# Sigmoid through tanh, GpSimd powers for the query norms, other orders of transfers, bias products and score products in a fused attention and mixture-of-experts layer

**Profile.** How to read it: one execution, slowest core, us unless ns; L and a number is a source line. 1 busy time by engine, 2 the same in 40 slices (tenths; PEclk the granted TensorE clock), 3 DMA queues, 4 the chain that set the end, 5 groups by cost and what they waited for, 6 DMA issues and landing times.

```text
span 69.1 us, 1697 instructions; the slowest of 8 cores (65.6 to 69.1 us)
## 1 busy us (share of the span) xinstructions
PE 60.0 (87%) x654; PEld 47.1 (68%) x658; DVE 44.3 (64%) x135; ACT 34.2 (49%) x89; POOL 11.6 (17%) x33
## 2 busy tenths in 40 slices
PE   5984999992997199999998997999999799999960
PEld 2344788672774199889543396777899687789950
DVE  0056180699968952414989889799993077999310
ACT  5120502371688035560576996478843428684400
POOL 4000000760089044000026000700000040000000
PEclk9999999999999965558999999999999999999999
DMA  0699999999999830000000000000000000000001
GB/s 0 104 184 264 262 275 293 375 385 171 225 346 277 333 128 0 5 0 9 0 0 0 0 14 0 0 0 0 0 0 0 0 9 0 0 0 0 0 0 38
DMA packets 3181, 6.39 MB, mean 92 GB/s; under 512 B 483, under 2 KB 1254, under 8 KB 3046
## 3 DMA queue, kind: packets, MB, share of 16 engines
q1 hardware_dynamic: 3174, 6.29, 31.5%
HBM read 6.23 MB, written 0.07 MB: 91 GB/s over the span
## 4 chain that ended last, share of the span: by engine, by line
PE 70%; DVE 12%; DMA 6%; issue 3%; ACT 3%; SPq 1%; DVEq 0%
PE ps L536 10%; PE ps L501 6%; DMA gates_sb<-in_gates 6%; PE ps L504 6%; PE ps L507 5%; PE ps L421 5%; PE ps L520 4%; PE ps L283 4%; PE ps L467 3%; DVE rel_c L871 3%; DVE rel_a L869 2%; PE ps L382 2%; PE ps L296 2%; PE ps L324 2%; PE ps L316 2%
## 5 line engine op out<-in xcount | busy, mean ns | idle before, releaser
L283 PE MATMUL ps<-const-bfloat16-1.0 128*128 128x512 bf16 x36 | 10.5, 425 | 0.9 <-PEq L1154 0.8
L710 ACT ACTIVATE tanh_f<-ps,st_half_t 128x256 f32<-128x256 f32 x16 | 7.2, 469 | 2.0 <-PE ps L507 1.9
L501 PE MATMUL ps<-w_hi,nT_hi 128*128 128x512 f32 x16 | 6.8, 426 | 0.9 <-ACT nT_hi L607 0.9
L283 PEld LDWEIGHTS ps<-const-bfloat16-1.0 128*128 128x128 bf16 x40 | 3.9, 105 | 4.9 <-issue 2.3
L1074 DVE SCALAR_TENSOR_TENSOR h_f<-ps,rt_w,a_f 128x256 f32<-128x256 f32 x16 | 7.0, 477 | 0.0
L504 PE MATMUL ps<-w_lo,nT_hi 128*128 128x512 f32 x16 | 6.5, 407 | 0.0
L507 PE MATMUL ps<-w_hi,nT_lo 128*128 128x512 f32 x16 | 6.0, 396 | 0.0
L1069 DVE SCALAR_TENSOR_TENSOR a_f<-tanh_f,ps 128x256 f32<-128x256 f32 x16 | 5.9, 413 | 0.0
L607 ACT ACTIVATE hT_f<-ps 128x512 f32<-128x512 f32 (+1 forms) x8 | 4.4, 544 | 3.0 <-PE ps L520 1.9
L607 ACT ACTIVATE w_hi<-w_sb 128x512 fp32r<-128x512 f32 x8 | 4.7, 618 | 0.0
L822 DVE TENSOR_TENSOR w_lo<-w_sb,w_hi 128x512 fp32r<-128x512 f32 x7 | 4.5, 679 | 0.0
(11 more groups left out here) (209 smaller groups left out, 119.3 us busy)
## 6 DMA issues: line engine op xcount, KB each, us to landing
w_sb<-in_w SPq DMA_DIRECT2D x8, 256.0 KB, 10.5
w_sb<-in_w SPq DMA_DIRECT2D x1, 1024.0 KB, 13.6
woutT_sb<-in_w_outT SPq DMA_DIRECT2D x1, 512.0 KB, 9.2
wq_sb<-in_w_q SPq DMA_DIRECT2D x1, 512.0 KB, 8.9
gates_sb<-in_gates SPq DMA_DIRECT2D x1, 320.0 KB, 4.4
ups_sb<-in_ups SPq DMA_DIRECT2D x1, 320.0 KB, 6.0
downs_sb<-in_downs SPq DMA_DIRECT2D x1, 320.0 KB, 6.3
rows_sb<-in_rows SPq DMA_DIRECT2D x1, 264.0 KB, 8.2
```

Of the source, the lines that this page charges most:

```text
L283: pe.matmul(ps[:, bank, :], ones[:, 0:P], ones, start=True, stop=True)
L501: pe.matmul(ps[:, GU_BANKS[e], :], nT_hi[:], w13_hi[:, e, :], start=True, stop=False)
L710: act.activation(tanh_f[:, e, :], ps[:, GU_BANKS[e], 0:F], ACT.Tanh, scale=st[l]["half_t"][:]).then_inc(s["tanh_f"], 1)
```

**Starting point.**

| what | us |
|---|---|
| runs of the kernel before | 71.50 and 73.17 (median 72.34) |
| the profiled execution, its own time | 70.84 |
| its span on the slowest core, core 6 | 69.1 |
| spans of the eight cores | 65.6 to 69.1 |
| mean granted clock, of full speed | 1.000 and 0.999 on cores 4 and 5; 0.950 to 0.975 on the other six |
| busy on core 6: TensorE / VectorE / ScalarE / GpSimd | 60.0 / 44.3 / 34.2 / 11.6 |

**Computes.**

```
y  = moe(x, cond)                       # 8 experts, top 2, leaky gate * up, plus a shared expert
x' = x + attention(y)                   # 16 heads of width 8
q, k, v = projections(layernorm(x') * g_norm)       # 16 heads of width 64, one key and value head
q = q / |q| * q_scale ; k = k / |k| * k_scale       # floor 1e-12 below the norms
pos  = distances of two tokens
h    = silu(layernorm(pos @ w0 + b0) * g0)
h    = silu(layernorm(h @ w1 + b1) * g1)
bias = (h @ w2 + b2)[i - j]                         # per head
x'' = layernorm(softmax(8 q k + bias, causal, one null key) v @ Wout) * g_out
out = x' + two rounds of a top-2 SwiGLU mixture (8 experts, 128 to 256 to 128, rmsnorm) on x''
```

**Patch.** The change has these parts.

1. **Sigmoid.** silu(x) = h (tanh(h) + 1) with h = x/2. `half_rstd` now delivers half the scale (factor 4 under the root), ScalarE does one Tanh, and `rel_silu` is one VectorE instruction in place of three. ScalarE keeps one table set all through.
2. **rel network.** The gain g0 is multiplied into the rows before the first product, so `rel_rows` has a second half (one more VectorE instruction on 3 partitions) and the first product is 256 columns wide in place of 128. The products that add a bias (L373, L427 before) are put ahead of the ones that wait for data, and the transposes go to bank 6. One dummy product is put behind the second of them (`"xgT": 1`).
3. **Query norms.** The floor is taken on the plain sums, the power -0.5 is taken by GpSimd on 128x8 values in each half, `rstd` is no longer in `scale`, and `inv_var` goes.
4. **Orders.** TensorE does `query_squares(0)` ahead of the key transpose, `bias_mm` ahead of `scores(0)`, and `query_squares(1)` ahead of `scores(1)`. VectorE adds the bias before either `scale`, and `v_c` comes after `scale(1)`.
5. **Low halves.** All eight are on VectorE. `split_hi(1)` of ScalarE goes behind the copy to `kTb`, `split_hi(3)` ahead of the first exponential.
6. **Transfers.** `rows` is issued behind `woutT` in place of ahead of `att` and has 400 columns in place of 528; `wq` is issued ahead of `w13[1]`.

```diff
-WARM = {"start": 6, "gates": 3, "ups": 1, "yT": 1, "kj": 1, "b_prob": 2, "oT_b": 1, "pT_c": 17, "pT_c2": 7, "z0": 1}
+WARM = {"start": 6, "gates": 3, "ups": 1, "yT": 1, "kj": 1, "b_prob": 2, "oT_b": 1, "xgT": 1, "pT_c": 17, "pT_c2": 7, "z0": 1}
...
-            sp.dma_start(rows_sb[:], rows).then_inc(d["rows"], 16)
             sp.dma_start(att_sb[:], att).then_inc(d["att"], 16)
             sp.dma_start(woutT_sb[:].rearrange("p c n -> p (c n)"), w_outT).then_inc(d["woutT"], 16)
+            sp.dma_start(rows_sb[:], rows).then_inc(d["rows"], 16)
...
-                if e == 2:
+                if e == 1:
                     sp.dma_start(wq_sb[:].rearrange("p c n -> p (c n)"), w_q).then_inc(d["wq"], 16)
...
-            pe.matmul(ps[:, 1, 0:D], rel_at("at_pos"), rel_rows[:], start=True, stop=True).then_inc(s["rel_mm"], 1)
+            pe.matmul(ps[:, 1, 0:2 * D], rel_at("at_pos"), rel_rows[:].rearrange("p a n -> p (a n)"), start=True,
+                      stop=True).then_inc(s["rel_mm"], 1)
...
+            pe.wait_ge(s["rel_ss"], 1)
+            pe.wait_ge(s["rel_pre"], 1)
+            pe.matmul(ps[:, 1, D:2 * D], rel_at("at_b"), rel_rows[:, 0, :], start=True, stop=False)
             pe.wait_ge(s["rel_silu"], 1)
...
-            pe.matmul(ps[:, 1, 0:D], rel_a[:], w1_c, start=True, stop=False)
-            pe.matmul(ps[:, 1, 0:D], rel_at("at_b"), rel_rows[:], start=False, stop=True).then_inc(s["rel_mm"], 1)
+            pe.matmul(ps[:, 1, D:2 * D], rel_a[:], w1_c, start=False, stop=True).then_inc(s["rel_mm"], 1)
...
+            pe.wait_ge(s["rel_ss"], 2)
+            pe.wait_ge(s["rel_pre"], 2)
+            pe.matmul(ps[:, 1, 2 * D:2 * D + CH], rel_at("at_b"), rel_at("b2"), start=True, stop=False)
+            warm(WARM["xgT"], 7)
             pe.wait_ge(s["rel_silu"], 2)
...
-            def query_norms(i):
-                v = HEAD_HALVES[i]
-                act.wait_ge(s["mq"], i + 1)
-                link(act.activation(lq[:, v], mq[:, v], ACT.Ln, scale=LN_SCALE))
-                act.activation(rq[:, v], lq[:, v], ACT.Exp, scale=-0.5, bias=main_at("log_shift")).then_inc(s["rq"], 1)
...
             act.wait_ge(s["rel_pre"], 1)
-            act.activation(rel_a[:], rel_b[:], ACT.Exp, scale=-1.0).then_inc(s["rel_exp"], 1)
+            act.activation(rel_a[:], rel_b[:], ACT.Tanh).then_inc(s["rel_tanh"], 1)
+            act.wait_ge(d["rows"], 16)
             act.activation(scrap[:], row("null_k_row"), ACT.Square, accum_out=null_stat[:, 0:1]).then_inc(s["null_ss"], 1)
...
-            pool.wait_ge(s["w13_hi"], 1)
-            pool.tensor_tensor(w13_lo[:, 0, :], w13_sb[:, 0, :], w13_hi[:, 0, :].bitcast(F32),
-                               ALU.subtract).then_inc(s["w13_lo_first"], 1)
             pool.wait_ge(s["rk_in"], 1)
             pool.tensor_tensor(rk[:], rk_in[:], power, ALU.pow).then_inc(s["rk"], 1)
+            for i, v in enumerate(HEAD_HALVES):
+                pool.wait_ge(s["mq"], i + 1)
+                pool.tensor_tensor(rq[:, v], mq[:, v], powers, ALU.pow).then_inc(s["rq"], 1)
...
-                dve.tensor_scalar(rel_a[:], rel_a[:], 1.0, None, ALU.add).then_inc(s["sig_den"], 1)
-                dve.wait_ge(s["sig_den"], n + 1)
-                dve.reciprocal(rel_c[:], rel_a[:]).then_inc(s["sig"], 1)
-                dve.wait_ge(s["sig"], n + 1)
-                dve.tensor_tensor(rel_c[:], rel_c[:], rel_b[:], ALU.mult).then_inc(s["rel_silu"], 1)
+                dve.scalar_tensor_tensor(rel_c[:], rel_a[:], 1.0, rel_b[:], ALU.add, ALU.mult).then_inc(s["rel_silu"], 1)
...
-                dve.scalar_tensor_tensor(c_prob[:, v], scores_c(i), rstd[:], keys_of(rq[:, v]), ALU.mult,
-                                         ALU.mult).then_inc(s["c_scaled"], 1)
+                dve.tensor_tensor(c_prob[:, v], scores_c(i), keys_of(rq[:, v]), ALU.mult).then_inc(s["c_scaled"], 1)
```

More of the change, by code:

```diff
@@ L142, in att_at @@
             return att_sb[:, ATT_AT[name][0]:ATT_AT[name][1]]
-        center, power = main_at("center"), main_at("power")
+        center, powers = main_at("center"), main_at("power")
+        power = powers[:, 0:1]
         xT = early_at("xT")
@@ L385, in bias_mm, with query_squares @@
                 return mm
+            def query_squares(i):
+                pe.wait_ge(s[("sq_q_low", "sq_q_high")[i]], 1)
+                for hp in range(4 * i, 4 * i + 4):
+                    for b in range(NB):
+                        at = 2 * (hp - 4 * i)
+                        mm = pe.matmul(ps[b * SEQ:(b + 1) * SEQ, (0, 7)[i], at:at + 2],
+                                       sq_q[:, hp, b * SEQ:(b + 1) * SEQ], main_at("pair_of"), start=True, stop=True)
+                mm.then_inc(s["ssq_mm"], 1)
             pe.wait_ge(s["b_prob"], 1)
@@ L468, in out_mm @@
                 return mm
-            query_squares(0)
             queries(6, 8).then_inc(s["qc_mm"], 1)
+            pe.wait_ge(s["rel_bd"], 1)
+            bias_mm(0, SEQ // NB).then_inc(s["bias_mm"], 1)
             pe.wait_ge(s["kTb"], 2)
@@ L475, in _ @@
             scores(0)
-            pe.wait_ge(s["rel_bd"], 1)
-            bias_mm(0, SEQ // NB).then_inc(s["bias_mm"], 1)
+            query_squares(1)
             scores(1)
-            query_squares(1)
             pe.wait_ge(s["bias"], 1)
@@ L1013, in turn @@
                 dve.transpose(pT_c[:, v], c_prob[:, v, 0:SEQ]).then_inc(s["pT_c"], 1)
-            query_squares(0)
-            dve.wait_ge(s["rstd"], 1)
-            dve.scalar_tensor_tensor(v_c[:], ps[:, 4, CD:2 * CD], rstd[:], row("null_v_row"), ALU.mult,
-                                     ALU.subtract).then_inc(s["v_c"], 1)
-            scale(0)
+            split_lo(1)
             dve.wait_ge(s["bias_mm"], 1)
@@ L1023, in _ @@
                               key_bias[:].unsqueeze(1).broadcast_to([P, CH, SEQ]), ALU.add).then_inc(s["bias"], 1)
+            query_squares(1)
+            scale(0)
             add_bias(0)
-            query_squares(1)
             greatest(0)
@@ L1029, in _ @@
             scale(1)
+            dve.wait_ge(s["rstd"], 1)
+            dve.scalar_tensor_tensor(v_c[:], ps[:, 4, CD:2 * CD], rstd[:], row("null_v_row"), ALU.mult,
+                                     ALU.subtract).then_inc(s["v_c"], 1)
             total(0)
```

110 lines of the change are left out of this document (49 added, 61 removed).

**Estimate beforehand.** Bounds: the full-clock chain through TensorE (65.6 us) plus the worst core's clock loss. Terms -1.4 - 1.4 - 0.9 + 0.8 = -2.9 give 62.7; plus 2.0 late start, 1.7 around the span and 0.8 for runs: 67.2, forecast 67.3, range 65.4 to 69.9.

**Outcome.** Faster: a run takes 6.2% less time than it did.

| | before | after |
|---|---|---|
| time, median of the runs | 71.53 us (71.09 to 73.17, 10 runs) | 68.00 us (66.72 to 68.30, 11 runs) |
| ratio after / before | | 0.9375, 95% interval 0.9312 to 0.9439 |
| profiled execution: time, slowest span | 70.84, 69.1 | 68.3, 66.6 |
| cores with a mean clock under 0.98 in it | 6 of 8 | 0 of 8 |

What follows compares the result with a forecast made beforehand.

Steps and rivals of the forecast that it cites:

- Start and first sigmoid, -1.4: Up to L938: wider first product +0.2, one sigmoid pass and earlier bias product; everything behind 1.36 us earlier, TensorE latest.
- Second sigmoid, -1.4: From L938 to the first queries: 3.45 us becomes 2.05 with one sigmoid pass and the low half on VectorE.
- Queries to bias, -0.9: From first queries to position bias: 4.66 us becomes 3.74, as first scores move behind `bias_mm` and the bias product goes.
- Bias to `scale(1)`, +0.8: From the bias to `scale(1)`: reordering adds 0.6 us, and 0.2 more for GpSimd's `x_b` and `rstd` alongside.
- GpSimd beside VectorE: Powers beside two-input VectorE instructions: 0.2 us taken; by the skill's rule about 1.1, making the sum -1.8.
- The power of 128x8: GpSimd's query-norm powers: 0.6 to 1.0 us each, costing nothing, since up to 1.4 each was taken as covered.
- The clock, "I expect the clock not to fall there": TensorE's holes ahead of the two transposes shrink from 1.6 and 1.8 us to some 0.1 and 0.4; no clock fall.
- the late start: At the start, the late clock rise of 1.98 us on core 3 stays, giving a slowest span of 64.7.
- the next wall: Ahead of values product L458: the 17 dummies end at 30.7, just under its 30.9, and bound any further gain.
- gain taken back by GpSimd without a fall of the clock: Rival, chance 0.13: VectorE slowed beside GpSimd, full-clock gain 2.0 us; 68.2 without a clock fall, 69.5 with one.
- the falling clock: Rival, chance 0.33: TensorE's clock still falls on some core, giving 68.6 us.
- the slow power: Rival, chance 0.04: the 128x8 power takes 4.56 us each, making the kernel 1.9 slower, 74.2; decides from 3.6 each.

Runs made afterwards that it cites:

- a_sig3_lo0: The changed kernel with both sigmoids back to three VectorE passes and the low half of expert 0 back on GpSimd: 69.36 us, 0.9623 of before.
- a_lo0_gpsimd: The changed kernel with the low half of expert 0 computed on GpSimd as before: 67.25 us, 0.9402 of before.
- b_holes_filled: The kernel before, with only dummy matmuls (6 and 7) added ahead of TensorE's two waits for the sigmoid: 69.99 us, 0.9817 of before.
- a_sig3_late_products: The changed kernel with three-pass sigmoids, bias products back behind the transposes and no dummy ahead of the second: 70.60 us.
- a_gates6: The changed kernel with 6 instead of 3 dummy matmuls on TensorE ahead of the first wait for the gate weights: 66.36 us, 0.9294 of before.

**Why the prediction was right, and where it was not.**

**Start and first sigmoid, -1.4.** From the down products to `oT_b` (L938, L932) it took 20.53 - 9.58 = 10.95 and takes 23.14 - 13.59 = 9.55 on core 7 and 9.62 on core 3: -1.40 and -1.33. The size is right, one step under it is not: behind the sigmoid VectorE is the later one, not TensorE. L403 starts at 17.30 on core 3, released by `b_prob`, and TensorE had 0.5 to spare.

**Second sigmoid, -1.4.** `oT_b` to the queries: 3.45 before, 25.18 - 23.14 = 2.04 now; 2.05 was said. Part of the working was luck, as a_sig3_lo0 shows: the 1.1 that GpSimd took on core 4 was not the same on every core, and it did not come back with the three passes.

**Queries to bias, -0.9.** 4.66 before, 3.94 on core 7: -0.7. **Bias to `scale(1)`, +0.8.** 2.09 before, 31.80 - 29.12 = 2.68: +0.6. The term of 0.2 for GpSimd beside VectorE measured 0. The two errors cancel by luck; the stretch to the values product gave -3.0 where -2.9 was said. The runs split the timelines' 24.25 - 21.31 = 2.94 so: 1.57 for the passes, 0.73 for the early products with the dummy, and 0.64 for all the rest.

**GpSimd beside VectorE.** Additions and subtractions with both inputs in SBUF took 0.43 beside powers of 1.65, so nothing was taken back. The Trainium skill (page "SBUF — State Buffer", section "Who interferes with whom") would have VectorE instructions with two inputs from SBUF contend with a GpSimd instruction that reads it, and by that the sum was to be -1.8. For powers the measurement decides against that. The section's other statement, that in a two-port mode the first to issue holds the shared ports for its whole instruction and the other waits, agrees with a_lo0_gpsimd: a copy of 0.17 became 1.24 beside GpSimd's subtraction (no trace shows in which mode the copy ran).

**The power of 128x8** was mis-sized: 0.6 to 1.0 was taken, 1.65 measured (over the 1.4 that the prediction named as a sign of being wrong), 2.9 times that of 128x1 (0.57). The bound beside it was wrong too. The prediction's text had 1.4 each as free and 3.6 each as the point from which the kernel is slower; the first was too strict by 0.25, and twice 1.65 already takes the whole gain, since the hole behind it brings the clock down. That second cost was in no term of mine.

**The clock, "I expect the clock not to fall there".** Right: 11 of 96 cores against 354 of 448. The slowest spans split the gain. They go from 69.9 to 68.25 with the holes filled and nothing else (b_holes_filled), 1.65 for the clock, and from there to 65.35 in the four executions of after without a late core, which is the path's 2.9.

**The step that missed is the late start**, "What stays is the late rise at the start, 1.98 on core 3". The prediction took core 3's delay in one execution as the worst. In the execution profiled after, the slowest core begins its down products at 13.59, 4.0 behind the 9.58 that the sum was made on, and it is a late starter in place of one with a fallen clock. Over the executions, the slowest span less the stretch and the tail gives the start of the last core as an estimate: 68.25 - 24.24 - 31.9 = 12.1 for b_holes_filled, 65.35 - 21.31 - 31.75 = 12.3 in four executions of after, and 66.4 - 21.31 - 31.75 = 13.3 in the other eight. In the four the forecast is 0.2 too high, in the eight the late core adds 1.0, and that is the 0.7 missed and more. Part of the nearness is luck: the 0.8 added for the spread of the runs stood for no step of the chain, and without it the forecast would have been 66.5, 0.6 below even the 67.06.

The late core need not be new. Of the 94 full-clock spans of the kernel before, 15 are 69.1 to 70.0 and none lies between 66.8 and 69.1, which is about 4 above the 65.6. No kept trace of that kernel has such a core, so that they start late is argued; but core 5 of a_sig3_late_products, with a span of 68.9 at a clock of 1.000, does:

```profile
13.54 1.35 PE L323 MATMUL ps<-h_a,downs_sb 128*128 128x128 f32 x10
```

Before, such cores were hidden, since cores with a fallen clock ended as late. Why a core is 4 late rather than 2 is open; what all of them have in common is gate passes of 2.5, and a_gates6 shows what to do about it.

**Not foreseen at all** was the gap in the scores, 0.2 to 1.0 on three cores of after. It costs up to 1.3 of the 2.9 (22.57 on core 5 by the timelines, where clean cores have 21.31), and no time, since those cores don't end last. Nor were the 17 dummies "the next wall": they leave 0.5 idle ahead of the values product. The rivals: gain taken back by GpSimd without a fall of the clock (68.2) and the falling clock (68.6) lie near the 68.0 in time, each for a reason that did not occur; of the slow power, a price between forecast and rival came true, and it was just covered.

**What to carry over.**

Where many cores must all finish, ask of each gain on which core it falls: here a transfer held back made the early cores faster and the kernel not, and three more dummies ahead of a late load, which slow every early core by up to 1 us, took away the late cores (0.6 us by the ratios, 1.6 by the medians). Look at more than one execution before a delay is called the worst. Keep TensorE's holes short even where nothing is waited for, by moving real products into them first and dummies next; a hole costs its length and may cost the clock behind it. And a chain names the last one to arrive, not the only one: before removing it, look how far behind it the next one is (0 here for `split_lo(1)`). Where a chain says "issue", count instructions: a gap that keeps its number when the order changes belongs to no operation.

**What the runs showed of the hardware.**

- TensorE's granted clock, mid-kernel: with a hole of 1.5 to 1.84 us on most cores it fell (mean under 0.99) on half to four fifths of them (52 of 104, 354 of 448), and a window shows 0.50 behind the hole. With one of 1.16 it was 4 of 48, no more than without such a hole (11 of 96). In one execution eight equal holes of 1.66 brought down five cores.
- A power on GpSimd: 0.57 for 128x1, 1.65 for 128x8.
- A copy or an add of VectorE with one input, from SBUF, that begins beside a GpSimd subtraction of 1.3 ends when GpSimd does (1.24 for 0.17, 1.33 for 0.22). An add that began before it took 0.27, and a reciprocal beside it 0.95 as alone. Beside a power of 1.65, two-input operations from SBUF (0.43) and reads of PSUM (0.42) did not stretch.
- The granted clock of a core can read 1.000 while its products at the start take 2.51 for 1.38. That this is TensorE at half speed is argued from the durations: three more dummies ahead of it brought all eight cores to 1.28 to 1.38.
- TensorE may stand for 0.2 to 1.95 us on "issue" at a fixed count of its instructions (the 343rd matmul record here). It goes on 1.2 to 1.6 us after a 16 KB packet on the queue of kind "instruction" has landed, in 35 gaps of 35. With the last transfer held back the gap was gone on 8 of 8 cores in one run and on 7 of 8 in another.
